# A two-layer decoder on one core: the second expert layer's blocks write their rows by choice and token, and the routing loops are written out

## The edit

In layer 1 a block no longer stores its rows in order. GpSimd writes them to `ys` with two indirect DMAs of 128 rows, each row to the place k x 4096 + token' of its choice k and token (rows without a token go to a third part of 4096 rows). token' is 32 p + tile, so that one partition's tokens stand side by side; `zs` of layer 1 is kept in that order too. To know the choice from the list, the one-hot rows of the second choice are multiplied by 4096 (`SECOND`), and a few instructions behind the sum tell the choices apart and form `target`. ACT's store goes.

The last stage of layer 1 becomes a function of its own: SP and ACT load all of `ys` in order, eight pieces of four tiles for each choice, VectorE adds the rows of sequences 0 to 11, GpSimd those of 12 to 15, and SP and ACT store the sequences.

In both layers the routing's loops become Python loops, written out step by step for 16 sequences, and the statistics and normalising of the two sequences of padding go.

```diff
+def add_shared_rows(nc, ctx, n, x_res, share, ys, out, own_sems):
+    CHUNK, ALONE = 2 * TT, 12
+    back = [ctx.enter_context(nc.sbuf_tensor(f"{n}_back{k}", [P, TILES, D], F32)) for k in range(2)]
...
+    order = [0, 6, 1, 2, 7, 3, 4, 5]
+        def load(eng, k):
+            for i in order:
+                rows = ys[k * B * S:(k + 1) * B * S, :].rearrange("(p n) d -> p n d", p=P)
+                eng.dma_start(back[k][:, i * CHUNK:(i + 1) * CHUNK, :], rows[:, i * CHUNK:(i + 1) * CHUNK, :]).then_inc(rows_in[i], 16)
+        def keep(eng, b, kept):
+            eng.dma_start(out[b].rearrange("(t p) d -> p t d", p=P), tile_pair(x_res, b)).then_inc(kept, 16)
+        def _(sp):
+            load(sp, 0)
+            for b in range(ALONE):
+                sp.wait_ge(v_added, (b + 1) * TT)
+                keep(sp, b, v_kept)
...
+        def _(act):
+            load(act, 1)
+            for b in range(ALONE, B):
+                act.wait_ge(g_added, b - ALONE + 1)
+                keep(act, b, g_kept)
...
+        def _(dve):
+            for b in range(ALONE):
+                dve.wait_ge(rows_in[b * TT // CHUNK], 32)
+                for k in range(2):
+                    for t in range(TT):
+                        tile = b * TT + t
+                        e = dve.scalar_tensor_tensor(x_res[:, tile, :], back[k][:, tile, :], share[:, tile, k:k + 1], x_res[:, tile, :], ALU.mult, ALU.add)
...
+        def _(pool):
+            for b in range(ALONE, B):
+                pool.wait_ge(rows_in[b * TT // CHUNK], 32)
+                pair = slice(b * TT, (b + 1) * TT)
+                for k in range(2):
+                    pool.tensor_tensor(back[k][:, pair, :], back[k][:, pair, :], share[:, pair, k:k + 1].to_broadcast([P, TT, D]), ALU.mult)
+                pool.drain()
+                pool.tensor_tensor(back[0][:, pair, :], back[0][:, pair, :], back[1][:, pair, :], ALU.add)
+                pool.drain()
+                pool.tensor_tensor(tile_pair(x_res, b), back[0][:, pair, :], tile_pair(x_res, b), ALU.add).then_inc(g_added, 1)
...
-                with dve.Fori(0, B // 2, 1) as pair:
-                    for u in range(2):
-                        b = pair * 2 + u
+                for b in range(B):
+                    if b + 2 < B:
                         statistics(b + 2)
-                        choose(b, sc2[u])
-                        normalise(b + 2, u)
-                        number(b)
+                    choose(b, sc2[b % 2])
+                    if b + 2 < B:
+                        normalise(b + 2, b % 2)
+                    number(b)
...
+                def scatter(j):
+                    pool.wait_ge(yo_ready, YO0 + j + 1)
+                    for t in range(TT):
+                        pool.indirect_dma_start(ys, bass.IndirectOffsetOnAxis(ap=target[:, 2 * j + t:2 * j + t + 1], axis=0), yo[j % U][:, t, :], None).then_inc(y_out[j % U], 16)
                 pool.wait_ge(list_ready, 1)
                 for j in range(4):
                     fetch(j)
+                if not moe0:
+                    pool.wait_ge(target_ready, 1)
                 for j in range(NB):
                     fetch(j + 4)
                     split_w2(j + 2)
+                    if not moe0:
+                        scatter(j)
...
-                    store(g, c)
+                    if moe0:
+                        store(g, c)
...
+                            dve.tensor_scalar(hot_low[:, tile % 2, 0, :], iota[:, 0:P], low_f[:, tile, 0:1], None, ALU.is_equal)
+                            dve.tensor_scalar(hot_low[:, tile % 2, 1, :], iota[:, 0:P], low_f[:, tile, 1:2], SECOND, ALU.is_equal, ALU.mult).then_inc(low_made, 1)
...
+                    dve.tensor_tensor(squared[:, :], summed[:, :], summed[:, :], ALU.mult)
+                    dve.tensor_scalar(unused[:, :], summed[:, :], 0.0, 2.0 * B * S, ALU.is_equal, ALU.mult)
+                    dve.drain()
+                    dve.tensor_scalar(second[:, :], squared[:, :], float(MIDDLE * MIDDLE), 1.0, ALU.is_gt, ALU.mult)
+                    dve.drain()
+                    dve.tensor_scalar(shift[:, :], second[:, :], 1.0 / SECOND - 1.0, 1.0, ALU.mult, ALU.add)
+                    dve.scalar_tensor_tensor(beyond[:, :], second[:, :], float(B * S), unused[:, :], ALU.mult, ALU.add)
+                    dve.drain()
+                    dve.tensor_tensor(summed[:, :], summed[:, :], shift[:, :], ALU.mult)
+                    dve.drain()
...
-                        dve.wait_ge(y_out[c % U], g * 16)
+                        dve.wait_ge(y_out[c % U], g * (16 if moe0 else 32))
```

More of the change, by code:

```diff
@@ L1710, in normalise @@
                 def normalise(seq, u):
-                    if not isinstance(seq, int):
+                    if seq >= 2:
                         dve.wait_ge(z_kept[u], (seq - u) * 8)
@@ L1823, in shared_take @@
                     act.activation(s_y[:, :, :], y_ps[0][:, :].rearrange("p (t d) -> p t d", d=D), ACT.Copy).then_inc(s_taken, 1)
-                def step(b, u, last):
+                scores(0, 0)
+                for b in range(B):
                     if moe0:
                         shared_gate(b)
-                    if not last:
-                        scores(b + 1, 1 - u)
+                    if b + 1 < B:
+                        scores(b + 1, 1 - b % 2)
                     if moe0:
                         shared_take(b)
[L1833 to L1838, removed]
             @block.tensor
@@ L1882, in _ @@
                 logits(0, 0)
[L1883 to L1889, removed]
+                for b in range(B):
+                    if b + 1 < B:
+                        logits(b + 1, 1 - b % 2)
                     ranks(b)
@@ L1911, in expert_phase @@
         listed = sb("listed", [P, NH], U32)
+        if not moe0:
+            SECOND = 4096.0
+            target = sb("target", [P, NH], U32)
+            squared = sb("squared", [P, NH])
+            second = sb("second", [P, NH])
+            unused = sb("unused", [P, NH])
+            beyond = sb("beyond", [P, NH])
         summed = sb("summed", [P, NH])
@@ L2079, in _ @@
                     split_w2(j + 2)
+                    if not moe0:
+                        scatter(j)
+                if not moe0:
+                    for i in range(U):
+                        pool.wait_ge(y_out[i], 32 * ((NB - i + U - 1) // U))
             @block.tensor
@@ L2280, in _ @@
                 dve.scalar_tensor_tensor(listed[:, :], empty[:, :], float(MIDDLE), shift[:, :], ALU.add, ALU.subtract).then_inc(list_ready, 1)
+                if not moe0:
+                    dve.scalar_tensor_tensor(beyond[:, :], empty[:, :], float(MIDDLE), beyond[:, :], ALU.add, ALU.add)
+                    dve.drain()
+                    dve.scalar_tensor_tensor(target[:, :], beyond[:, :], 0.0, shift[:, :], ALU.add, ALU.subtract).then_inc(target_ready, 1)
                 if not moe0:
@@ L2383, in expert_phase @@
         rctx.close()
+        if not moe0:
+            add_shared_rows(nc, ctx, n, x_res, share, ys, out, own_sems)
+            nc.clear_and_free_semaphores(own_sems)
+            nc.all_engine_barrier()
+            return
         back = ctx.enter_context(nc.sbuf_tensor(f"{n}_back", [P, NG, D], F32))
```

48 lines of the change are left out of this document (36 added, 12 removed).

## What the kernel has to compute

```python
def _L1_ffn_ref(x, gate_w, w1, w2):          # E = 8 experts, TOP_K = 2
    gate_logits = jnp.einsum('bsd,ed->bse', x, gate_w)
    top_v, top_i = jax.lax.top_k(gate_logits, TOP_K)
    gates = jax.nn.softmax(top_v, axis=-1)
    combine = jnp.sum(jax.nn.one_hot(top_i, NUM_EXPERTS, dtype=x.dtype) * gates[..., None], axis=-2)
    out = jnp.zeros_like(x)
    for e in range(NUM_EXPERTS):
        h = jax.nn.relu(jnp.einsum('bsd,fd->bsf', x, w1[e]))
        y = jnp.einsum('bsf,df->bsd', h, w2[e])
        out = out + combine[..., e, None] * y
    return out
...
x = x + _L0_ffn_ref(_layernorm(x, axis=-1), ...)   # 64 experts, 8 per token, and a shared one
...
x = x + _L1_ffn_ref(_layernorm(x, axis=-1), L1_ffn_gate_w, L1_ffn_w1, L1_ffn_w2)
```

## Baseline

| | |
|---|---|
| three runs | 4442.54, 4442.48, 4426.69 us, median 4442.48 |
| profiled execution | 4437.77 us, its span 4436.1 us, mean granted TensorE clock 0.921 |
| routing, layer 0 | 930 to 1110 us of the span |
| routing, layer 1 | 3735 to 3822 |
| list, layer 1 | 3822 to 3866 |
| blocks, layer 1 | 3866 to 4347 |
| last stage, layer 1 | 4347 to 4436 |

### Profiler output for the unedited kernel

How to read it: one execution, slowest core, us unless ns; L and a number is a source line. 1 busy time by engine, 2 the same in 40 slices (tenths; PEclk the granted TensorE clock), 3 DMA queues, 4 the chain that set the end, 5 groups by cost and what they waited for, 6 DMA issues and landing times. The chain is left out here.

```text
span 4436.1 us, 100491 instructions
## 1 busy us (share of the span) xinstructions
PE 3828.3 (86%) x32500; PEld 3129.7 (71%) x32500; DVE 2627.8 (59%) x7922; ACT 1964.1 (44%) x4061; POOL 2233.2 (50%) x2350
## 2 busy tenths in 40 slices
PE   6999699965689999879869997999999997499991
PEld 5777577744478888757757775777777776399991
DVE  4775466658954443345546663766666665855553
ACT  2554255534223333312214443776777774155550
POOL 2333322212146666566645452777677774256665
PEclk8999799977899999989979998999999998599996
DMA  1000100000259999877740001333332331256554
GB/s 54 1 0 1 30 10 12 3 25 21 105 188 299 299 300 301 267 237 261 257 138 2 0 0 54 98 93 92 90 93 74 95 91 31 94 211 224 217 192 121
DMA packets 293459, 518.82 MB, mean 117 GB/s; under 512 B 103008, under 2 KB 136160, under 8 KB 282464
## 3 DMA queue, kind: packets, MB, share of 16 engines
q1 hardware_dynamic: 222656, 353.08, 24.1%
q0 software_dynamic: 37440, 102.29, 8.0%
q10 hardware_dynamic: 33120, 60.31, 3.6%
HBM read 375.55 MB, written 139.98 MB: 116 GB/s over the span
## 5 line engine op out<-in xcount | busy, mean ns | idle before, releaser
L2063 POOL DMA_INDIRECT L_ffn_xin<-zs,L_ffn_listed x460 | 498.5, 1084 | 298.4 <-issue 168.8
L581 POOL TENSOR_TENSOR L_xattn_p<-L_xattn_p,L_xattn_rsum 128x1024 f32<-128x1024 f32 x256 | 484.2, 1896 | 266.4 <-DVE L_xattn_rsum L685 266.4
L2426 POOL DMA_INDIRECT L_ffn_back<-ys,L_ffn_slots x320 | 314.1, 982 | 199.0 <-issue 91.5
L2095 PE MATMUL L_ffn_bank<-L_ffn_xT,L_ffn_w 128*128 128x256 f32 x1528 | 365.7, 382 | 4.5 <-ACT L_ffn_xT L2162 3.0
L714 ACT ACTIVATE L_xattn_p<-L_xattn_p,L_xattn_negmax 128x512 f32<-128x512 f32 x512 | 363.5, 716 | 2.0 <-DVE L_xattn_negmax L624 1.7
L1319 ACT ACTIVATE L_attn_pT<-L_attn_bank 128x384 f32<-128x384 f32 x512 | 223.4, 488 | 296.1 <-PE L_attn_bank L1425 157.0
L624 DVE CUSTOM_DVE_ANT_0 L_xattn_p<-L_xattn_scores,L_xattn_mask 128x512 f32<-128x512 f32 x512 | 329.6, 681 | 9.6 <-PE L_xattn_scores L784 4.1
L2162 ACT ACTIVATE L_ffn_xT<-L_ffn_bank 128x512 f32<-128x512 f32 (+1 forms) x230 | 136.7, 594 | 410.2 <-DVE L_ffn_yo L2324 199.5
L796 PE MATMUL L_xattn_turned<-ident,L_xattn_p 128*128 128x128 f32 x2048 | 282.2, 282 | 35.6 <-POOL L_xattn_p L581 20.2
L2095 PEld LDWEIGHTS L_ffn_bank<-L_ffn_xT,L_ffn_w 128*128 128x128 f32 x1528 | 277.5, 192 | 38.4 <-issue 4.8
L796 PEld LDWEIGHTS L_xattn_turned<-ident,L_xattn_p 128*128 128x128 f32 x2048 | 225.4, 142 | 98.0 <-POOL L_xattn_p L581 50.2
(11 more groups left out here) (384 smaller groups left out, 11193.5 us busy)
## 6 DMA issues: line engine op xcount, KB each, us to landing
L_ffn_w<-in_L_ffn_w SPq DMA_DIRECT2D x78, 1024.0 KB
L_ffn_w<-in_L_ffn_w SPq DMA_DIRECT2D x191, 384.0 KB
ys<-L_ffn_yo ACTq DMA_DIRECT2D x230, 256.0 KB
kv<-kv_v_row SPq DMA_DIRECT2D x128, 256.0 KB
L_xattn_k_raw<-kv SPq DMA_DIRECT2D x128, 256.0 KB, 2.7
L_xattn_v<-kv SPq DMA_DIRECT2D x16, 2048.0 KB, 9.2
kv<-kv_k_row SPq DMA_DIRECT2D x96, 256.0 KB
L_xattn_mask<-in_L_xattn_mask SPq DMA_DIRECT2D x256, 64.0 KB, 2.0
```

The costliest lines, as they stand in the source:

```text
L581: pool.tensor_tensor(p[:, s % 4, :, :], p[:, s % 4, :, :], rsum[:, s % 2, :, None].to_broadcast([P, 2, c.keys]), ALU.mult).then_inc(n_read ...
L2063: pool.indirect_dma_start(xin[j % U][:, t, :], None, zs, bass.IndirectOffsetOnAxis(ap=listed[:, 2 * j + t:2 * j + t + 1], axis=0)).then_in ...
L2095: return pe.matmul(out, a[0], b[0], start=first, stop=last)
L2426: pool.indirect_dma_start(back[:, i % NG, :], None, ys[0:NB * RB, :], bass.IndirectOffsetOnAxis(ap=slots[:, tile, k:k + 1], axis=0)).then_ ...
```

## Forecast, written ahead of the run

TensorE was taken to bound the second layer's block stage, GpSimd's issuing its last stage. The terms -35.2 + 2.2 - 10.1 - 8.5 + 7.2 = -44.4 us took 4437.8 to 4393.4 us, range 4369 to 4418.

## Timing with the edit

The kernel now needs 1.2% less time.

The changed kernel takes 4382.16 us at the median of four runs (4374.47 to 4390.23); the kernel before took 4441.18 beside it. The ratio is 0.988, with a 95% interval of 0.9856 to 0.9905. The profiled execution went from 4437.77 to 4375.95 us: 61.8 us less, where the prediction's sum said 44.4.

The account below looks back on a forecast made before the run.

Parts of the forecast that it names:

- Last stage: Second layer's end: gathers replaced by ordered loads, arithmetic split over VectorE and GpSimd; 87.9 to 52.7 us, saving 35.2.
- no slice of the page is above 301, so 42 is the lower end too: Last stage's transfers: 12.58 MB at 300 GB/s take 42 us, the highest rate in the page's rows being 301.
- The rival without exclusion: Last stage: VectorE and GpSimd run side by side, transfers bind; stage 47.4 us instead of 52.7, total 4388; chance 0.14.
- Way into the last stage: Between last copy and last stage: two GpSimd writes replace ACT's store, +2.2 us (bounds 1 and 5).
- I take both landings alike: Way into the last stage: ACT's store and GpSimd's write assumed to land equally late, within the +2.2 us.
- First routing: First layer's routing: written-out loops save 6.8 us of issue gaps, skipped padding 3.3; -10.1 us in all.
- The stalls that I left alone: First routing: VectorE's 128x128 product at L1788 waiting for GpSimd; left unchanged, with -5 and +5 us as bounds.
- Second routing: Second layer's routing: written-out loops save 5.2 us, skipped padding 3.3; -8.5 us in all.
- List: Second layer's list: comparisons split in two cost +5.8 us, four more dependent steps +1.4; +7.2 us in all.
- A line through both: List: a line through 78- and 382-column comparison times gives 0.26 us for 128 columns, so +5.8 us over 32 tiles.
- Block stage: Second layer's blocks: TensorE stays full, GpSimd's added writes stay off the path with 1.0 us to spare; 0 us.
- GpSimd as the bound: Block stage: writes slower than 0.95 us make GpSimd the limit; at 2.27 us each 52 us lost, total 4446; chance 0.11.

Follow-up runs that it names:

- run 3: Changed kernel with all 16 sequences of the last stage added by VectorE, none by GpSimd: stage 36.6 us in place of 43.6, ratio 0.9854 to the kernel before.
- run 6: Changed kernel with tokens numbered as before, so last-stage loads go in 1 KB pieces: 348 to 356 GB/s, stage 45.0 us in place of 43.6.
- Run 9: Changed kernel with GpSimd's sum in the first routing cut to 2 of 256 columns: VectorE's product 0.293 us, routing 170.8 us in place of 173.9.
- run 1: Kernel before with only both layers' routings written out: ratio 0.9962 to the kernel before, first routing 172.7 us, second 78.9 us.
- run 7: Changed kernel with the second comparison's factor 4096 read from an SBUF column, not a constant: 0.22 us in place of 0.16, list 45.1 us in place of 43.1.
- run 2: Kernel before with two more VectorE steps between the second layer's list and the first split: list to last copy 475.7 us in place of 479.7.
- run 4: Changed kernel with each block's row writes issued a second time into an unread tensor: list to last copy 531.6 us, ratio 1.0 to the kernel before.
- run 5: Changed kernel with only the last block stored by ACT in one piece: last copy to first load of the last stage 3.65 us in place of 8.4.

## Review

### Why the prediction was right, and where its terms were off

The mechanisms came out as forecast in the main. Five terms of the sum were mis-sized: last stage, list and block stage made the kernel faster than said, first routing and the way into the last stage slower. The two profiles differ by 17.5 us more than the sum said, and 9.2 of these are luck: 4.1 in the block stage and 5.1 in stretches that the change leaves alone. At the medians the gain is 59.0 us.

- **Last stage, -44.3 where the sum had -35.2.** Its parts were 6.3 to the first landing, 41.0 of arithmetic and 5.4 behind the last sum; they measured 4.9, 35.3 and 3.5. The arithmetic, most of the difference, was right in kind: VectorE and GpSimd exclude each other, though not wholly. By duration the two shares are 48 x 0.438 + 19.5 = 40.5 us; 5.2 of them overlapped. In the trace 15 of GpSimd's 16 instructions have a step of VectorE that ends 0.28 us after them, when GpSimd's next has begun. That GpSimd gives nothing on balance (run 3) stands in the forecast's own sum, 41.0 us for both against 31.0 for 64 multiply-adds at 0.484, and I didn't draw it out. The first landing was priced by a transfer rate that failed: "no slice of the page is above 301, so 42 is the lower end too" took the earlier trace rows for a limit, but TensorE sets the pace of that stretch, and its transfers are of another kind (run 6). Why the last store took 3.5 us no run shows, nor does a row give the 2.6 us behind the last byte in the rivals' sums.
- **Exclusion as such.** The Trainium skill (SBUF — State Buffer, "Who interferes with whom") has a VectorE instruction with two SBUF inputs and a GpSimd instruction that reads SBUF block each other. Runs 3 and 9 agree: a multiply-add takes 0.479 us alone and 0.751 at the mean of the 48, of which 16 run beside GpSimd, and the product 0.293 alone against 1.108 at the median. The rival without exclusion is out.
- **Way into the last stage, +5.3 where the sum had +2.2.** "I take both landings alike" held. The kernel before:

```profile
4345.14 0.34 ACTq L2205 DMA_DIRECT2D ys<-L_ffn_yo  x1
L2004 ACTq COMPARE_BRANCH  x1: 38/38/38, 4347.1 to 4347.1; - x1
```

 ACT's wait for its store ended 1.7 us after the issue there, and GpSimd's for its write 1.5 us after it in the changed kernel. The two writes cost 2.1 us more than the store's issue, as priced. What the sum left out is GpSimd's DRAIN behind that landing, 3.99 us on the way to the barrier; before, GpSimd was through with its own at 4341.4, ahead of the last copy. What the instruction waits for no run shows. 5.3 is a little over the upper bound of 5.
- **First routing, -6.3 where the sum had -10.1.** The gaps went as forecast (run 1). The stalls that I left alone took 3.2 us back: VectorE executes 12 instructions less and is still busy 139.9 us as in the earlier trace rows, because the 128x128 product went from 0.775 us at the mean (L1788) to 0.842 (L1855) and other lines grew too. Run 9 shows whose stalls these are. With 172.7 to 176.1 us in the ten profiles the term is -4 to -7.5. The bound of 5 us held, but for the slowest of the ten.
- **Second routing, -8.8 where the sum had -8.5.** It has no shared expert on GpSimd, and so no such stalls.
- **List, +1.4 where the sum had +7.2.** "A line through both" failed: both rows had a second column operand, which costs 0.06 us (run 7). Without one 128 columns take 0.16 us, so two halves cost 0.32 where one 128x256 comparison cost 0.34; what is left are mostly the four steps, priced rightly (1.45 us in the trace).
- **Block stage, -4.1 where the sum had 0.** TensorE stayed the bound and GpSimd kept 0.97 us of idle before a split, against the forecast's 1.0. The 4 us come from the start of the stage, and from a delay of half a microsecond (run 2); I had not looked at whether the first gathers meet the first split.
- **GpSimd as the bound** didn't come true. The timeline of VectorE's split and of GpSimd in one block shows both writes starting ahead of the split, and a fetch that starts under it:

```profile
4145.54 2.29 DVE L2428 TENSOR_TENSOR L_ffn_w<-L_ffn_w,L_ffn_w 128x2048 fp32r<-128x2048 f32 x1 [1.11 <-ACT L_ffn_w L2260]
4138.97 4.64 POOL L2134 TENSOR_TENSOR L_ffn_w<-L_ffn_w,L_ffn_w 128x2048 fp32r<-128x2048 f32 x1 [0.97 <-ACT L_ffn_w L2266]
4143.77 1.01 POOL L2143 DMA_INDIRECT ys<-L_ffn_yo,L_ffn_target  x1 [0.16 <-issue]
4145.08 0.98 POOL L2143 DMA_INDIRECT ys<-L_ffn_yo,L_ffn_target  x1 [0.30 <-issue]
4146.36 2.32 POOL L2129 DMA_INDIRECT L_ffn_xin<-zs,L_ffn_listed  x1 [0.30 <-issue]
```

 The second write runs 0.5 us into the split and isn't longer for it; the fetch is. All 78 writes took 0.96 to 1.01 us. The price of 0.95 held because of where the writes fall, with 1 us to spare in a block; run 4 has writes that start under the split, at 2.0 to 2.9 us.
- **The stretches left alone** are 5.1 us shorter in this pair of profiles. Over all runs the first routing starts anywhere from 923 to 935 us, and the stretch between the first list's start and the second routing takes 2618 to 2640 us in kernels that share its code. So 5 us are within the spread between executions and nothing that the change did.

### What to carry to other kernels

Before work is split between VectorE and GpSimd, price it as if the two took turns, and compare that with VectorE alone: the quarter given to GpSimd here cost 7 us in a stage of 44. A rate in the page's row is no limit: carry it over with an eye to the DMA share beside it, and only to transfers of the same kind and length of piece. Where GpSimd issues the last write of a stage, price what it does behind the landing, or let another engine do the last write: run 5, with a plain store by ACT in its place, got 4.7 us back. Where a stage starts with GpSimd issuing gathers, look at which of them meet VectorE's long instructions: a delay of half a microsecond moved the end by four.

### What the runs showed of the hardware that I had not expected

- An indirect write of 128 rows of 1 KB landed 1.5 us after its issue ended, a plain store of 256 KB 1.7 us after (kernel before) or 2.9 (run 5). GpSimd's DRAIN behind its last indirect write took 3.99 us in the changed kernel and 3.82 in run 5.
- Loads of 512 KB on two queues move 410 to 422 GB/s in pieces of 4 KB and 348 to 356 in pieces of 1 KB.
- In the second layer GpSimd's indirect transfers take 1.9 to 3.1 us when they start under VectorE's 2.29 us subtraction of two SBUF tensors (gathers in every kernel, writes in run 4; only one, 0.04 us into it in run 4, took 0.98), 0.94 to 1.16 otherwise. The Trainium skill (SBUF — State Buffer, "Who interferes with whom") excepts tensor_tensor from this; here the measurement decides.
- A comparison of 128 columns takes 0.16 us from start to start with a constant as its second operand and 0.22 with a column from SBUF, as much as one of 78 columns with such a column (0.21).
